# Hadamard products of a down matrix in two rounded terms, with GpSimd splitting the matrix in halves

**Trace summary.** How to read it: one execution, slowest core, us unless ns; L and a number is a source line. 1 busy time by engine, 2 the same in 40 slices (tenths; PEclk the granted TensorE clock), 3 DMA queues, 4 the chain that set the end, 5 groups by cost and what they waited for, 6 DMA issues and landing times.

```text
span 837.9 us, 15615 instructions
## 1 busy us (share of the span) xinstructions
PE 826.0 (99%) x5436; PEld 709.6 (85%) x5436; DVE 624.9 (75%) x1267; ACT 478.4 (57%) x953; POOL 471.2 (56%) x327
## 2 busy tenths in 40 slices
PE   8999999999999999999999999999999999999998
PEld 7888888888867899999999888888889988876688
DVE  6899999999997665665567788687676785436767
ACT  3666666666674565655553475743453435367743
POOL 6676767677684855575757021019948316718820
PEclk9999999999999999999999999999999999999999
DMA  8101010000005385556313150011111010030001
GB/s 340 43 20 38 19 38 19 28 28 19 19 1 188 146 283 184 184 166 193 110 32 94 59 201 14 1 52 51 38 38 38 14 63 1 1 151 4 2 2 51
DMA packets 23345, 62.19 MB, mean 74 GB/s; under 512 B 3137, under 2 KB 13633, under 8 KB 20225
## 3 DMA queue, kind: packets, MB, share of 16 engines
q1 hardware_dynamic: 21760, 57.35, 19.8%
q0 software_dynamic: 1536, 4.20, 1.6%
HBM read 50.00 MB, written 8.39 MB: 70 GB/s over the span
## 4 chain that ended last, share of the span: by engine, by line
PE 88%; DVE 6%; POOL 2%; ACT 2%; issue 1%; DMA 1%; SPq 0%; DVEq 0%; POOLq 0%
PE banks L102 26%; PE banks L104 26%; PE banks L103 26%; PE banks L1387 3%; POOL arenaC L875 1%; PE banks L1373 1%; PE banks L1023 1%; PE banks L967 1%; PE banks L966 1%; DVE x L1457 1%; DVE arenaB L1892 1%; PE banks L888 1%; PE banks L1010 1%; PE banks L1056 1%; DMA arenaC<-in_wqkv 1%
## 5 line engine op out<-in xcount | busy, mean ns | idle before, releaser
L2153 ACT ACTIVATE banks<-banks,small 128x512 f32<-128x512 f32 x128 | 84.9, 664 | 70.8 <-DVE small L1522 70.8
L1522 DVE TENSOR_REDUCE small<-banks 128x1 f32<-128x512 f32 x128 | 86.7, 677 | 4.4 <-PE banks L104 4.4
L104 PE MATMUL banks<-arenaC_rounded,arenaD_rounded 128*128 128x512 f32 (+1 forms) x256 | 89.4, 349 | 0.0
L102 PE MATMUL banks<-xnT_rounded,arenaD_rounded 128*128 128x512 f32 x224 | 87.8, 392 | 1.1 <-POOL arenaC_rounded L741 0.9
L103 PE MATMUL banks<-s_tok_rounded,arenaD_rounded 128*128 128x512 f32 x224 | 87.2, 389 | 0.0
L104 PE MATMUL banks<-xnT_rounded,arenaD_rounded 128*128 128x512 f32 x192 | 74.8, 390 | 0.0
L104 PE MATMUL banks<-xnT_rounded,arenaC_rounded 128*128 128x512 f32 x192 | 74.7, 389 | 0.0
L102 PE MATMUL banks<-arenaC_rounded 128*128 128x512 f32 (+1 forms) x192 | 70.9, 369 | 1.2 <-DVE arenaC L1537 0.6
L1537 DVE SCALAR_TENSOR_TENSOR arenaC<-banks,small,arenaC 128x512 f32<-128x512 f32 x96 | 71.2, 741 | 0.0
L103 PE MATMUL banks<-arenaD_rounded,arenaC_rounded 128*128 128x512 f32 (+1 forms) x192 | 67.9, 354 | 0.0
L727 POOL TENSOR_TENSOR arenaD_rounded<-arenaC,ones 128x512 fp32r<-128x512 f32 x30 | 31.3, 1042 | 47.4 <-DVE arenaC L1537 46.5
(11 more groups left out here) (445 smaller groups left out, 2689.3 us busy)
## 6 DMA issues: line engine op xcount, KB each, us to landing
arenaD<-in_wexp SPq DMA_DIRECT2D x8, 1060.0 KB, 5.8
arenaD<-in_wexp SPq DMA_DIRECT2D x8, 1024.0 KB
arenaC<-in_wqkv SPq DMA_DIRECT2D x16, 384.0 KB, 3.0
arenaD<-in_wexp SPq DMA_DIRECT2D x8, 512.0 KB, 3.6
slots<-arenaB SPq DMA_DIRECT2D x1, 2560.0 KB, 9.9
arenaB<-in_sw SPq DMA_DIRECT2D x1, 2084.0 KB, 7.5
arenaC<-in_wo SPq DMA_DIRECT2D x1, 2048.0 KB, 15.3
arenaC<-slots SPq DMA_DIRECT2D x8, 256.0 KB, 3.2
```

Of the source, the lines that this page charges most:

```text
L102: pe.matmul(o, r(lhs[0]), r(rhs[0]), start=start, stop=False)
L104: return pe.matmul(o, r(lhs[1]), r(rhs[0]), start=False, stop=stop)
L1522: dve.tensor_reduce(negmax[:, n % 4:n % 4 + 1], bank[3 + n % 4][:, :], AX.X, ALU.max, negate=True).then_inc(max_done, 1)
L2153: act.activation(prob[r], prob[r], ACT.Exp, bias=negmax[:, r:r + 1], accum_out=rowsum[:, r:r + 1]).then_inc(exp_done, 1)
```

**Old kernel.**

| what | before |
|---|---|
| time, median of 3 runs | 839.54 us (839.54 to 840.06) |
| span of the profiled execution | 837.9 us |
| TensorE busy | 826.0 us (99%) |
| VectorE busy | 624.9 us (75%) |
| ScalarE busy | 478.4 us (57%) |
| GpSimd busy | 471.2 us (56%) |
| TensorE's share of the chain that ended last | 88% |
| VectorE's share of it | 6% |
| mean granted TensorE clock | 1.000 |

**Task.**

```python
x = x + s * g                      # layer 1 ends
xn = _layernorm(x, axis=-1)        # layer 2: attention s, feed-forward g
...
xn = _layernorm(x, axis=-1)        # layer 3
s = _L3_attn_ref(xn, ...)
g = _silu(_L3_ffn_ref(xn, W1, W2, W3))
x = x + s * g

def _L3_ffn_ref(x, W1, W2, W3):    # x (2, 512, 256), W1, W3 (1024, 256), W2 (256, 1024)
    hidden = jax.nn.silu(x @ W1.T) * (x @ W3.T)
    hidden = fwht(hidden)          # length 1024, butterflies, scaled by 1/sqrt(1024)
    return hidden @ W2.T
```

**Change tried.** The matrix of signs is rounded once on GpSimd into `signs_r`. GpSimd splits `w_down3` into a rounded part (placed where `had_b` lies) and its rest, 1,024 columns at a time: the first half behind layer 1's reciprocal roots, the second behind the existing split of layer 2's projection weights and before layer 2's reciprocal roots. Each of the four products with the signs becomes two accumulating products with rounded operands, and waits for GpSimd's count `had_done`. `mhalf` is cut from 256 to 32 columns.

```diff
-        mhalf = sb("mhalf", [P, 256])
+        signs_r = sb("signs_r", [P, P])
+        mhalf = sb("mhalf", [P, 32])
...
+            def split_signed(half):
+
+                v, hi = part(arenaD, 7168 + 1024 * half, 1024), part(arenaB, 10240 + 1024 * half, 1024)
+                pool.tensor_tensor(r(hi), v, ones[:, 0:1].to_broadcast([P, 1024]), ALU.mult).then_inc(had_done, 1)
+                pool.wait_ge(had_done, 2 * half + 2)
+                pool.tensor_tensor(r(v), v, rounded(hi), ALU.subtract).then_inc(had_done, 1)
+
             if layers > 1:
+                pool.wait_ge(con_in, 16)
+                pool.tensor_tensor(signs_r[:, :].bitcast(F32R), con[:, C_HAD:C_HAD + P], ones[:, :], ALU.mult).then_inc(had_done, 1)
                 rsqrt(1)
+                pool.wait_ge(wff3_in, 16)
+                pool.wait_ge(sh_ready, NT)
+                split_signed(0)
...
                 pool.wait_ge(wq_rounded, 1)
                 pool.tensor_tensor(r(v), v, rounded(hi), ALU.subtract).then_inc(wq_split, 1)
+                split_signed(1)
                 rsqrt(2)
...
                     for i in parts:
-                        pe.matmul(bank[HAD_BANK[i]][:, :], con[:, C_HAD:C_HAD + P], w_down3[:, 2 * i:2 * i + 2, :].rearrange("p f d -> p (f d)"),
-                                  start=True, stop=True).then_inc(had_ready, 1)
+                        pe.wait_ge(had_done, 3 if i < 2 else HAD0)
+                        for m in (had_b, w_down3):
+                            mm = pe.matmul(bank[HAD_BANK[i]][:, :], signs_r[:, :].bitcast(F32R), r(m[:, 2 * i:2 * i + 2, :].rearrange("p f d -> p (f d)")),
+                                           start=(m is had_b), stop=(m is w_down3))
+                        mm.then_inc(had_ready, 1)
...
                     if t == NT - 1 and layers > 2:
-                        pe.wait_ge(wff3_in, 16)
                         pe.wait_ge(silu_done, NT // 2 + NT // 2)
                         hadamard((0, 1))
```

More of the change, by code:

```diff
@@ L324, in build @@
         w_down3 = part(arenaD, 7168, NF * D, r="p (f d) -> p f d", f=NF)
+        HAD0 = 5
         had_b = part(arenaB, 10240, NF * D, r="p (f d) -> p f d", f=NF)
@@ L837, in _ @@
                     pool.tensor_tensor(v[1][:, :, 1], v[0][:, :, 0], v[0][:, :, 1], ALU.subtract).then_inc(had_done, 1)
-                    pool.wait_ge(had_done, 2 * stage + 2)
+                    pool.wait_ge(had_done, HAD0 + 2 * stage + 2)
                 rotary_values()
@@ L867, in _ @@
                 pool.tensor_tensor(r(hi), v, ones[:, 0:1].to_broadcast([P, NF * D]), ALU.mult).then_inc(had_done, 1)
-                pool.wait_ge(had_done, 7)
+                pool.wait_ge(had_done, HAD0 + 7)
                 pool.tensor_tensor(r(v), v, rounded(hi), ALU.subtract).then_inc(had_done, 1)
@@ L1413, in _ @@
                         values3(u - LAG3)
-                pe.wait_ge(had_done, 8)
+                pe.wait_ge(had_done, HAD0 + 8)
                 for t in range(NT):
```

**Outcome.** The edit cost 0.84% of the run time.

The changed kernel takes 846.89 us (median of five runs, 846.62 to 847.02) against 839.94 us (839.54 to 840.11, five runs): 6.95 us more, a ratio of 1.0084 with a 95% interval of 1.0072 to 1.0096. The span of its profiled execution is 845.2 us. TensorE is busy 827.9 us of it (98%), VectorE 632.4, ScalarE 477.8 and GpSimd 480.7, and TensorE's mean granted clock is 0.998.

What follows compares the result with a forecast made beforehand. TensorE, busy 99% of the span, was taken to set the end unless made to wait; VectorE's delay of up to 6.0 us less 0.8 gave 5.2, or 1.5 at best; 4.3 more was taken: 843.8 us, between 839.5 and 846.0.

Steps and rivals of the forecast that it cites:

- tiny products: VectorE's small products at 496.19 us would wait to 498, until GpSimd's operation ends; the delay is smaller if they slip through.
- the small products of the first batch: On VectorE at 496.19 us: they would wait to 498, where GpSimd's work on the first half ends.
- the two long products behind the second half: On VectorE: held behind GpSimd's two second-half operations, so the first batch's values end near 510 us instead of 504.2.
- the at most 6.0 us of the prediction: The normalization that TensorE waits for at 518.33 us would come up to 6.0 us late; less 0.8, 5.2 more.
- The gain that was set against it: Second pair of Hadamard products, where TensorE is bound by itself: rounded products take 0.8 us off the end.
- the first pair: First pair of Hadamard products: worth little, since the transposes behind wait for VectorE's normalization and begin at 518.33 us anyway.
- a case with a delay of 2.3: If VectorE's tiny operations slip through, the delay is one GpSimd operation, some 2.3 us, and the sum 1.5 us.

**Why the prediction missed the size.**

**Main cause.** The change is slower by 6.95 us because GpSimd's four operations of 1,024 columns hold VectorE's operations off until they end, on the chain that TensorE waits for. Two normalizing operations of layer 1 took 4.39 us instead of 0.73, and two products of two columns 1.84 and 2.23 instead of 0.16: 7.41 us, of which 7.1 arrive at layer 2's transposes. With the same GpSimd work cut into operations of 256 columns the kernel took 842.17 us, 2.7 above before instead of 7.0, and with rounded products on a tile that is ready, without GpSimd's splitting, 839.61, the same as before. The Trainium skill's page "SBUF — State Buffer", in the section "SBUF: two separate sides", says that the port pair which GpSimd shares with some VectorE operations, those with two inputs in SBUF among them, is an exclusive lock for a whole instruction and not a split of bandwidth. The traces agree with it: a held operation ends just behind GpSimd's, at 497.86 against 497.71.

**That the kernel would be slower, and by VectorE's chain, held.** The prediction read it from the 4.46 us that VectorE's product of 1,024 columns took beside GpSimd's existing split of layer 2's weights, against 1.23 alone, and expected tiny products to be held too; two were, by 1.7 and 2.1 us, though not the ones that it named.

**Where the first half would strike was wrong.** The prediction did not reckon with layer 1's normalizing operations at all, and let the wait begin at the small products of the first batch, with the two long products behind the second half. In fact the normalization itself was held, twice in a row, by 3.66 us in all. The small products and the long corrections behind it then met no GpSimd work but the existing split, as before, and the second half held two small products of the second batch. So the path to the at most 6.0 us of the prediction was another than the one that gave 7.1, and that the two lie so near is in part luck.

**The gain that was set against it did not exist.** The prediction took 0.8 us off the end for the second pair of products, since TensorE seemed bound by itself there. The products do shrink, but they stood over a latency: transposes, ScalarE's copy, VectorE's rounded rests, projections. With the rounded products alone TensorE waited 0.54 us there and the time was 839.61 against 839.48. For the first pair the prediction had counted nothing, and there it held.

**Then the sum was cut too far.** A delay of 6.0 us less 0.8 was weighed against a case with a delay of 2.3, and 4.3 was taken, with a range up to 846.0; measured are 846.89. The mis-sized term is the delay of VectorE's chain: 7.1 us in place of 5.1 (the 4.3 with its 0.8 put back).

**TensorE's clock was not foreseen, but in the whole change it has little share.** Behind waits of 0.94 and 1.98 us the granted clock stood at 0.54 and then 0.61 for two stretches of 2 us, near the lower of its two levels (1.2 and 2.4 GHz); that is 1.7 us of TensorE's work, an estimate from these two stretches. With the first half's split alone this counts: the kernel took 844.64 us, and 842.83 with filling products that keep the clock whole there; one run without them, whose clock was 1.000, took 842.66. In the whole change the lost work falls into a later wait of TensorE, 1.89 us long, for ScalarE's values that come out of VectorE's chain. With the same filling products in the whole change that wait was 3.31 us instead and the time stayed at 846.94. There the clock fell behind the longer wait, but the one run of four with a mean clock of 1.000 took 846.49: by this one run at most some 0.4 of the 6.95 us are the clock's.

**What to carry to other kernels.**

Before work is given to an idle GpSimd, list VectorE's operations in that stretch that work from SBUF and lie on a chain that another engine waits for: each can lose the rest of the GpSimd operation in progress, however small it is itself. If the work must be there, cut it into short operations, which here took 4.3 of 7.0 us back, though GpSimd's own total grew. And before time saved on a busy engine is counted, look at what the shortened work was covering: an engine without a gap in its timeline can be a few tenths of a microsecond away from having to wait, as TensorE was here.

**What the runs showed of the hardware beyond what was expected.**

- A normalizing operation on VectorE with one operand of 256 columns and two values for each partition, all in SBUF, is held by GpSimd as a product of two operands is: up to 2.50 us for one that takes 0.41 alone.
- A product of two columns (0.16 us alone) is held until GpSimd's operation ends, as one of 1,024 is: it took 2.23 us.
- When GpSimd's operation ends and another of its own is queued, VectorE's waiting operation got in first in two places: in the changed kernel GpSimd's operation at 506.64 lasted 2.89 us instead of 1.89, with 1.1 us of VectorE's long product inside, and with operations of 256 columns three small products went in one by one, 0.57, 0.54 and 0.54. It is not always so: in the kernel before, a VectorE product of 256 columns that began at 292.23 took 3.16 us, until two GpSimd operations of 2.41 and 2.43 us were both over.
- TensorE's granted clock fell behind waits of 0.94 and 1.98 us with 0.44 of work between, and behind single waits of 3.41 and 3.31; behind a single wait of 1.89 us it stayed at 1.00.
